# Last layer of a four-layer gated cross-attention stack: new start, wide reciprocals, another sparse order, another bank for the last output

## The chip, the cores and the metric

One Trainium2 chip, one of its cores. The metric is the device time of one execution in microseconds (us), the median of several executions; less is better.

## The reference, cut to what matters

Four layers work on x, two sequences (b = 0, 1) of 512 tokens of width 128. Each layer adds a gated cross-attention to 77 context tokens and then a gated feed-forward block, each behind a layer norm. All is float32. The change lies in the feed-forward block of the last layer, which is the sum of two attentions:

```python
def _dense_branch(X, wqkv, wo):                 # 8 heads of 64, causal, 512 tokens
    Q, K, V = jnp.split(jnp.einsum('bth,hnd->bntd', X, wqkv), 3, axis=-1)
    Q = _rope(Q, pos, 32, 10000.); K = _rope(K, pos, 32, 10000.)   # turns 32 of the 64 columns
    att = where(causal, einsum('bnqd,bnkd->bnqk', Q, K) / sqrt(64), -inf)
    return heads(softmax(att) @ V) @ wo

def _mosa_branch(X, router_w, wqkv, wo):        # 8 heads, each on its own 64 tokens
    scores = einsum('bth,hn->bnt', X, router_w)
    idx = sort(top_k(scores, 64)); gates = sigmoid(scores[idx])
    ...  # the same attention on the 64 picked tokens, times the gate, put back at idx
    return out @ wo
```

The output is x plus a gate times that sum, in both sequences.

## The kernel before, in words

The five engines run one program each, written out by hand; every engine works its own list in order and waits on semaphores. `h[b]` is the normed x of sequence b, with the 128 channels on the partitions. Everything below is in `final_layer`, which each engine has (TensorE from L1134, ScalarE from L1635, VectorE from L2234, GpSimd from L2477, the DMA queue at L464 to L471).

**Dense heads.** Two heads make a pair, so there are eight pairs r = 0 to 7, four for each sequence. `prepare(r)` on TensorE projects queries and keys of a pair (two products of 128x512), ScalarE's `pair(r)` copies them to `QK`, the DMA queue moves the 16-row halves that the rotation swaps from `QK` to `SW` (four transfers), and GpSimd's `rope(r)` makes three instructions of 128x1024 of it. Pair 0 is done otherwise: TensorE also computes the swapped rows as one product with 128 columns of `wd`, and VectorE (`rope_queries`) and GpSimd (`first_keys`) rotate.

**Turns.** Each pair has three turns, by tiles of 128 queries: n = 3r is tile 3, n = 3r + 1 is tile 2, n = 3r + 2 is tiles 0 and 1; so there are `NS` = 24 turns. A turn passes through: `scores(n)` (TensorE), `maxima(n)` (VectorE: adds the causal mask, then takes row maxima), `exps(n)` (ScalarE, which also sums the rows into `dend`), `turn(n)` (TensorE transposes the weights), `turned(n)` (ScalarE copies them back), `weigh(n)` (TensorE, times V), and after the third turn `take(r)` (ScalarE). The scores and the projected pairs share four banks of PSUM by a ring of two places (`RING`, L102): the place of turn n + 2 is that of turn n. The loop of each engine runs over n; TensorE does `scores(n + 1)`, `turn(n)`, `weigh(n - 1)` in iteration n, VectorE `maxima(n + 1)`, ScalarE `turned(n)` and `exps(n + 1)`.

**Row sums.** After a pair's third turn VectorE's `recip(r)` (L2272) takes the reciprocals of the 8 sums of each row, and `widen` (L1765) spreads them to 512 columns (`wide`); TensorE's `spread(r)` transposes these into bank 7, and VectorE's `norm(r)` multiplies the pair's output by them.

**Sparse heads.** They run in between, as steps that all use PSUM bank 7 one after the other; the table `FILL` (L116) says at which of three places of which iteration each step stands: `columns` and `ranks` (which tokens were picked; VectorE's eight rounds of `top` before them clear the eight largest values of each row, eight times), `gather` and `angles` (products with one-hot matrices, which VectorE's `one_hots` builds), `slots`, `swapped`, `qk`, `v`, `scores`, `weights`, `sums`, `out0`, `out1`, `y`. `values(n)` makes V of tile n, and `spread` uses bank 7 too. A step waits in `bank7_free` until the step before it in that order has left the bank. Because an engine works its list in order, a step that waits on TensorE holds up the turns behind it.

**End.** After the loop come `weigh(23)`, the last `spread` and `(1, "y")`: four products of `wod` with the dense outputs and four of `spz` with the sparse ones, in bank 7; then VectorE adds the result to x and the DMA queue stores it.

`keep_clock` (L501) issues products whose result nobody reads; two calls stand at the start of the last layer.

Of the kernel before, what the change touches and what calls it, by code (L numbers as in the profile page):

```python
# [113 lines left out]


FILL = {1: (("values", 4), None, None),  # L116
        2: (("values", 5), None, None),
        3: (("values", 6), None, None),
        4: (("values", 7), None, ("spread", 0)),
        5: ((0, "columns"), None, None),  # L120
        6: ((0, "ranks"), None, None),
        7: (None, None, ("spread", 1)),
        8: ((0, "gather"), (0, "angles"), None),
        9: ((0, "slots"), (0, "swapped"), None),
        10: ((0, "qk"), (0, "v"), ("spread", 2)),
        11: ((0, "scores"), None, None),
        12: ((0, "weights"), (1, "gather"), None),
        13: ((0, "sums"), (1, "angles"), ("spread", 3)),
        14: ((0, "out0"), (0, "out1"), None),
        15: ((0, "y"), None, None),  # L130
        16: ((1, "slots"), (1, "swapped"), ("spread", 4)),
        17: ((1, "qk"), (1, "v"), None),
        18: ((1, "scores"), None, None),
        19: ((1, "weights"), None, ("spread", 5)),
        20: ((1, "sums"), None, None),
        21: ((1, "out0"), (1, "out1"), None),
        22: (None, None, ("spread", 6))}
SPARSE = [f for n in sorted(FILL) for f in FILL[n] if f and f[0] in range(B) and f[1] != "y"]
BANK7 = [("tokens", 1)] + [f for n in sorted(FILL) for f in FILL[n] if f] + [("spread", 7), (1, "y")]
# [128 lines left out]
def build(nc, A, out):  # L268
    with ExitStack() as ctx:
# [227 lines left out]
        def _(pe):  # L497
# [312 lines left out]
            def attention3():  # L810
# [1815 lines left out]
```

## Time and profile before

| what | us |
|---|---|
| median of 3 runs | 535.73 (535.57 to 539.47) |
| the profiled execution, its own time | 533.74 |
| its span, first to last instruction | 531.7 |
| TensorE busy | 459.7 (86%) |
| VectorE busy | 288.7 (54%) |
| ScalarE busy | 231.8 (44%) |
| GpSimd busy | 95.3 (18%) |

Times in the rows count from the start of the span. PE is TensorE, DVE VectorE, ACT ScalarE, POOL GpSimd, SP the DMA queue. A matmul of float32 shows as two records, so one of 512 columns reads as x2. In the timeline, rows that follow one another without a pause are merged, and in square brackets stands how long the engine was idle before the row and what ended it. PEclk is the granted share of TensorE's full clock.

### The profile page before, as it was taken

What the parts mean: (1) busy time and instruction counts of PE and PEld (TensorE: products, weight loads), DVE (VectorE), ACT (ScalarE), POOL (GpSimd) and SP (SyncE); (2) the same over time, 40 slices, a digit from 0 to 9 for tenths busy, and PEclk for the clock granted to TensorE, in tenths of its full rate; (3) what the DMA queues carried; (4) which work ended last, traced back from release to release, by engine and by line L of the source; (5) the groups of instructions that cost most, each with busy time, mean ns of one, the idle gap of its engine ahead of it and who ended that gap; (6) DMA issues with size and microseconds to landing.
All of it is one profiled execution on the core that took longest, in us unless ns stands there. A gap on an engine that the chain in (4) does not pass through costs nothing.

```text
span 531.7 us, 6969 instructions
## 1 busy us (share of the span) xinstructions
PE 459.7 (86%) x2696; PEld 260.1 (49%) x2696; DVE 288.7 (54%) x569; ACT 231.8 (44%) x447; POOL 95.3 (18%) x83
## 2 busy tenths in 40 slices
PE   5889999979998885888789988879896998997886
PEld 3334433645763332777337744323563475455563
DVE  1667765343244445863255645464888376346661
ACT  4455563311323655543443354445674355425460
POOL 3000000231400002441000000020554505042300
PEclk9999999889999997998899999999898899999799
DMA  8500000800000000000000020001110000101000
GB/s 351 225 2 2 1 1 0 304 1 0 1 0 2 0 0 1 1 2 0 0 2 0 1 79 1 0 2 20 20 22 6 15 7 15 20 2 41 1 0 21
DMA packets 4594, 15.54 MB, mean 29 GB/s; under 512 B 1361, under 2 KB 1618, under 8 KB 4050
## 3 DMA queue, kind: packets, MB, share of 16 engines
q1 hardware_dynamic: 4562, 15.10, 8.5%
q8 instruction: 22, 0.36, 0.3%
q14 instruction: 10, 0.08, 0.1%
HBM read 12.73 MB, written 0.52 MB: 25 GB/s over the span
## 4 chain that ended last, share of the span: by engine, by line
PE 64%; DVE 19%; ACT 9%; issue 4%; POOL 1%; DMA 1%; SPq 0%; ACTq 0%; DVEq 0%; POOLq 0%
PE PS L499 57%; DVE mxd L2253 2%; PE PS L1195 2%; PE PS L732 2%; ACT wmoe L1669 2%; ACT xc L1379 2%; DVE mx L1814 1%; DVE wmoe L1807 1%; ACT xc L1380 1%; DVE keys L1961 1%; POOL wmoe L2474 1%; DMA cst<-const_dram 1%; PE PS L570 1%; DVE hp L1759 1%; DVE PS L2246 1%
## 5 line engine op out<-in xcount | busy, mean ns | idle before, releaser
L499 PE MATMUL PS<-PTB,keys 128*64 128x128 f32 (+4 forms) x416 | 47.7, 410 | 0.1
L1669 ACT ACTIVATE wmoe<-PS,mxd 128x512 f32<-128x512 f32 (+3 forms) x64 | 33.0, 525 | 9.0 <-DVE mxd L2253 8.8
L2492 POOL TENSOR_TENSOR den<-den,cst 128x1024 f32<-128x1024 f32 x7 | 17.3, 2468 | 86.7 <-DMA den<-wmoe 86.7
L499 PE MATMUL PS<-keys,PTB 32*128 32x231 f32 (+2 forms) x384 | 29.2, 343 | 3.0 <-DVE keys L1936 1.6
L499 PEld LDWEIGHTS PS<-PTB,keys 128*64 128x64 f32 (+3 forms) x416 | 23.5, 152 | 16.6 <-issue 13.4
L1961 DVE TENSOR_REDUCE keys<-PS 128x9 f32<-128x693 f32 x32 | 26.6, 873 | 9.2 <-PE PS L499 9.2
L1681 ACT COPY PTB<-PS 128x768 f32<-128x768 f32 (+1 forms) x24 | 20.8, 868 | 24.1 <-PE PS L1195 23.9
L2474 POOL TENSOR_TENSOR wmoe<-wmoe,mx 128x616 f32<-128x616 f32 x16 | 19.5, 1216 | 64.6 <-DVE mx L1816 64.6
L499 PE MATMUL PS<-x,cst 128*128 128x512 f32 x32 | 18.6, 681 | 13.5 <-DMA cst<-const_dram 6.0
L499 PE MATMUL PS<-wmoe 64*128 64x512 f32 (+3 forms) x128 | 25.8, 503 | 4.4 <-ACT wmoe L1669 4.4
L499 PEld LDWEIGHTS PS<-keys,PTB 32*128 32x128 f32 (+1 forms) x384 | 20.8, 184 | 17.6 <-issue 12.7
L1195 PE MATMUL PS<-cst,wmoe 128*128 128x128 f32 x160 | 23.0, 284 | 6.8 <-ACT wmoe L1669 6.8
L1504 ACT ACTIVATE PT<-PS 116x512 f32<-116x512 f32 (+1 forms) x32 | 17.4, 598 | 23.5 <-PE PS L499 23.5
L1759 DVE TENSOR_TENSOR hp<-PS,xc 128x512 f32<-128x512 f32 x16 | 11.1, 692 | 29.6 <-ACT xc L1380 29.5
L2253 DVE TENSOR_REDUCE mxd<-PS 128x2 f32<-128x1024 f32 (+3 forms) x32 | 25.6, 822 | 0.8
L1374 ACT ACTIVATE sq<-PS 128x512 f32<-128x512 f32 x16 | 9.6, 597 | 34.3 <-PE PS L499 34.3
L1195 PEld LDWEIGHTS PS<-cst,wmoe 128*128 128x128 f32 x160 | 18.0, 144 | 12.9 <-ACT wmoe L1669 9.4
L1630 ACT ACTIVATE PTB<-PS 128x512 f32<-128x512 f32 x20 | 11.8, 597 | 23.9 <-PE PS L499 23.9
L2482 POOL TENSOR_TENSOR wmoe<-wmoe,cst 128x512 f32<-128x512 f32 x1 | 1.3, 1264 | 109.7 <-ACT wmoe L1643 109.7
L499 PE MATMUL PS<-OT,PTB 128*128 128x512 f32 x40 | 19.6, 600 | 1.3 <-DVE PTB L2113 0.8
L499 PEld LDWEIGHTS PS<-wlate,PTB 128*128 128x128 f32 x128 | 16.7, 191 | 7.2 <-issue 7.2
L2226 DVE SCALAR_TENSOR_TENSOR htok<-PS,rt,htok 128x128 f32<-128x128 f32 x56 | 15.7, 344 | 8.1 <-PE PS L499 8.1
(340 smaller groups left out, 968.9 us busy)
## 6 DMA issues: line engine op xcount, KB each, us to landing
wmoe<-w_dram SPq DMA_DIRECT2D x2, 2048.0 KB, 11.9
den<-wmoe SPq DMA_DIRECT2D x28, 64.0 KB, 2.3
wa<-wa_dram SPq DMA_DIRECT2D x4, 256.0 KB, 6.0
wlate<-ew_dram SPq DMA_DIRECT2D x2, 512.0 KB, 5.4
wd<-wd_dram SPq DMA_DIRECT2D x1, 1024.0 KB, 8.8
wlate<-wm_dram SPq DMA_DIRECT2D x1, 1024.0 KB, 4.8
cst<-const_dram SPq DMA_DIRECT2D x1, 738.0 KB, 7.3
cst<-const_dram SPq DMA_DIRECT2D x1, 670.5 KB, 4.8
```

The costliest lines, as they stand in the source:

```text
L499: return nc.tensor.matmul(o, l, r, start=start, stop=stop, skip_group_check=True)
L1195: last = nc.tensor.transpose(PS[:, 4 + z, c * 128:(c + 1) * 128], PR[n % 2][:, z, c * 128:(c + 1) * 128], ident)
L1504: A_(P0[3 * c + g][0:m, :], PS[0:m, 3 + g, :], ACT.Exp, scale=0.5).then_inc(S("st_exps"), 1)
L1630: A_(PTB[:, 4 + n % 4, :], PS[:, 2 + n % 2, :], ACT.Silu if n < 4 else ACT.Gelu).then_inc(S("ex_act"), 1)
L1669: A_(PR[n % 2][:, z, to:to + (t + 1) * 128], PS[:, ring_banks("turn", n).start + z, to:to + (t + 1) * 128], ACT.Exp, bias=mxd[:, n % 2, k, ...
L1681: nc.scalar.copy(PTR[n % 2][:, :, 0:width], PS[:, 4:6, 0:width]).then_inc(S("d_turned"), 1)
L1759: v.tensor_tensor(h[b], PS[:, centre_bank(i, b), :], xc[:, b, :], ALU.mult).then_inc(S(f"ln_h_{b}"), 1)
L1961: last = v.tensor_reduce(mxn[:, 2 * half + t, :].rearrange("p (g r) -> p g r", r=32)[:, :, 12:15], PS[:, 0:NG, t * 256:t * 256 + GK].rearr ...
L2226: last = v.scalar_tensor_tensor(total, part, rt[:, 9, at:at + 1], total, ALU.mult, ALU.add)
L2253: v.tensor_reduce(mxd[:, n % 2, k, :], both[:, :, to:to + (t + 1) * 128], AX.X, ALU.max, negate=True).then_inc(S("d_max"), 1)
L2474: g.tensor_tensor(tile, tile, mx[:, t % 2, :].unsqueeze(2).to_broadcast([128, 8, SK]), ALU.subtract).then_inc(S("at_pool_diffs"), 1)
L2492: g.tensor_tensor(turned, turned, table("ropes"), ALU.mult).then_inc(S("d_roped"), 1)
```

## The change

**Start.** Both `keep_clock` calls are gone. The wait for the output of the third cross-attention (`st_y_placed`) moves behind the first `prepare`. `prepare(1)` moves up to just behind pair 0, ahead of the layer norm of sequence 1. The swapped rows of pair 0 are computed as two full products with `wswap`, two 128-column blocks of `wd` that nothing else reads, which GpSimd clears and fills earlier in the kernel (behind its wait for `x_ready_0`, before `differences`); VectorE then needs two instructions of 128x512 for them in place of four of 32x512. The token transposes leave `router` for a function of their own, and `scores(0)`, `scores(1)` and `turn(0)` move ahead of V, the router of sequence 1 and the loop, which now begins at n = 1.

**Reciprocals.** `recip` is one reciprocal that reads each sum 64 times and writes the 512 columns; `widen` and `recd` are gone. It moves from iterations n = 3, 6, 9, ... to n = 4, 7, 10, ...

**Order.** `FILL` is another table, `top` runs two rounds in each of n = 1 to 4, the four `one_hots` of sequence 0 stand together at n = 7, and ScalarE's exponential of the sparse scores stands at the end of its iteration (`SOFT`).

**End.** The output of sequence 1 goes to `LAST_BANK`, a bank of the ring: the four sparse products (`last_sparse`) before `turn(23)`, three dense ones before `weigh(23)`, and the last one at the end.

```diff
-FILL = {1: (("values", 4), None, None),
...
-        4: (("values", 7), None, ("spread", 0)),
-        5: ((0, "columns"), None, None),
...
+LAST_BANK = ring_banks("turn", NS - 2).start
+FILL = {2: (("values", 4), None, None),
+        3: (("values", 5), None, None),
+        5: ((0, "columns"), None, ("spread", 0)),
+        6: ((0, "ranks"), ("values", 6), None),
+        7: (("values", 7), None, None),
+        8: ((0, "gather"), None, ("spread", 1)),
...
+        23: (("spread", 6), None, None)}
+SOFT = {11: 0, 17: 1}
...
+        wswap = [wd[:, at:at + 128] for at in (640, 1024)]
...
-                pe.wait_ge(S("st_y_placed"), FIRST["y_placed"] + B)
...
+                def last_sparse():
+
+                    pe.wait_ge(S("sp_taken"), made(1, "out1"))
+                    pe.wait_ge(S("d_exps"), 2 * tiles_done(NS - 2))
+                    for q in range(4):
+                        mm(PS[:, LAST_BANK, :], spz[:, q, :], GT[q], start=(q == 0), stop=False)
+
+                def last_dense(*pairs):
+
+                    for q in pairs:
+                        pe.wait_ge(S("d_normed"), NHD // 2 + q + 1)
+                        last = mm(PS[:, LAST_BANK, :], wod[:, q, :], AVT[:, 1, q, :], start=False, stop=(q == 3))
+                    if q == 3:
+                        last.then_inc(S("last_y"), 1)
...
-                keep_clock(3, 512, 512)
                 pe.wait_ge(S("ln_h_0"), 8)
                 prepare(0)
-                mm(PS[:, 2, :], wd[:, 256:384], h[0]).then_inc(S("d_swapped"), 1)
+                pe.wait_ge(S("st_y_placed"), FIRST["y_placed"] + B)
+                pe.wait_ge(S("pool_set"), POOL_SET["swap"])
+                for j in (1, 0):
+                    mm(PS[:, 2 + j, :], wswap[j], h[0]).then_inc(S("d_swapped"), 1)
+                prepare(1)
                 ln_centre(7, 1)
                 router(0)
                 ln_variance(7, 1)
+                scores(0)
+                tokens(0)
...
-                keep_clock(3, 512, 512)
...
-                for n in range(NS):
+                turn(0)
+                for n in range(1, NS):
...
+                    if n == NS - 1:
+                        last_sparse()
                     turn(n)
...
+                last_dense(0, 1, 2)
                 weigh(NS - 1)
                 filler(("spread", PAIRS - 1))
-                filler((1, "y"))
+                last_dense(3)
...
-                    link(v.reciprocal(recd[:], dend[:, r % 2]))
-                    widen(wide, recd[:], 64).then_inc(S("d_wide"), 1)
+                    v.reciprocal(wide.rearrange("p (t z f) -> p t z f", t=TB, z=2),
+                                 dend[:, r % 2].unsqueeze(3).to_broadcast([128, TB, 2, 64])).then_inc(S("d_shares"), 1)
...
-                    if n % 3 == 0 and n > 0:
+                    if n % 3 == 1 and n > 3:
                         recip(n // 3 - 1)
-                    for k in ((2, 3), (4,), (5,), (6,), (7,))[n] if n < 5 else ():
-                        top(k)
+                    if n <= 4:
+                        top(2 * n - 2)
+                        top(2 * n - 1)
...
-                    if 6 <= n <= 7:
-                        one_hots(0, 2 * n - 12, 2 * n - 11)
+                    if n == 7:
+                        one_hots(0, 0, 1, 2, 3)
```

What stands on TensorE at the start of the last layer, before: the first row makes keep_clock's products, `hp` is h, `wmoe` 128x512 the scores of turn 0, 128x384 of turn 1, L1150 the token transposes, L1195 the transposes of a turn.

```order
L499 MATMUL PS<-cst 128x512 x2
L499 MATMUL PS<-hp,wd 128x512 x3
L499 MATMUL PS<-x,cst 128x512
L499 MATMUL PS<-hp,rw0 8x512
L1150 MATMUL PS<-cst,hp 128x128 x4
L499 MATMUL PS<-sq,cst 128x512
L499 MATMUL PS<-wd,hp 128x512 x2
L499 MATMUL PS<-cst 128x512 x2
L499 MATMUL PS<-wmoe 128x512 x2
L499 MATMUL PS<-wd,hp 128x512 x2
L499 MATMUL PS<-hp,wd 128x512 x2
```

The same place now (L1154 and L1199 are the two kinds of transposes):

```order
L501 MATMUL PS<-hp,wd 128x512 x6
L501 MATMUL PS<-x,cst 128x512
L501 MATMUL PS<-hp,rw0 8x512
L501 MATMUL PS<-sq,cst 128x512
L501 MATMUL PS<-wmoe 128x512 x2
L1154 MATMUL PS<-cst,hp 128x128 x4
L501 MATMUL PS<-wd,hp 128x512 x2
L501 MATMUL PS<-wmoe 128x384 x2
L501 MATMUL PS<-wd,hp 128x512 x2
L501 MATMUL PS<-hp,rw0 8x512
L1154 MATMUL PS<-cst,hp 128x128 x4
L1199 MATMUL PS<-cst,wmoe 128x128 x8
```

Six products with `wd` now open the layer (pair 0, the two swapped ones, pair 1), and the scores of turn 0 stand ahead of the tokens and of V.

What stands on VectorE around iterations 4 and 5, before, from the last round but one of `top`: a round is MAX and MATCH_REPLACE, L2249 or L2246 with L2253 a `maxima`, L2311 to L2315 the step `columns`.

```order
L2290 MAX m<-yb 40x8
L2291 MATCH_REPLACE yb<-m,yb 40x512
L2249 TENSOR_TENSOR PS<-PS,cst 128x4x128
L2253 TENSOR_REDUCE mxd<-PS 128x2 x2
L2290 MAX m<-yb 40x8
L2291 MATCH_REPLACE yb<-m,yb 40x512
L2401 TENSOR_SCALAR yb<-yb 40x512
L2284 TENSOR_TENSOR wmoe<-wmoe,PS 128x512
L2246 TENSOR_TENSOR PS<-PS,cst 128x2x128
L2253 TENSOR_REDUCE mxd<-PS 128x2
L2311 COPY selT<-PS 128x4x8 x2
L2313 MEMSET selT 128x16
```

The same place now, from the `maxima` of turn 5:

```order
L2280 TENSOR_TENSOR PS<-PS,cst 128x4x128
L2284 TENSOR_REDUCE mxd<-PS 128x2 x2
L2307 RECIPROCAL sw<-pool_iota 128x512
L2320 MAX m<-yb 40x8
L2321 MATCH_REPLACE yb<-m,yb 40x512
L2320 MAX m<-yb 40x8
L2321 MATCH_REPLACE yb<-m,yb 40x512
L2435 TENSOR_SCALAR yb<-yb 40x512
L2277 TENSOR_TENSOR PS<-PS,cst 128x2x128
L2284 TENSOR_REDUCE mxd<-PS 128x2
L2341 COPY selT<-PS 128x4x8 x2
L2343 MEMSET selT 128x16
```

Between the `maxima` of turn 5 and the end of the selection (TENSOR_SCALAR) there were one round of `top` and now are the wide reciprocal and two rounds.

What stands on TensorE at the end, before: `cst,sw` is a `spread`, `cst,wmoe` x6 the transposes of turns 22 and 23, `wod` and `rt` the output products.

```order
L499 MATMUL PS<-PTB,keys 64x128 x8
L1222 MATMUL PS<-cst,sw 128x128 x4
L1195 MATMUL PS<-cst,wmoe 128x128 x6
L499 MATMUL PS<-PTB,keys 64x128 x6
L499 MATMUL PS<-PTB,keys 64x256 x2
L499 MATMUL PS<-PTB,keys 64x128 x2
L1222 MATMUL PS<-cst,sw 128x128 x4
L499 MATMUL PS<-wmoe,wod 128x512 x4
L499 MATMUL PS<-sq,rt 128x512 x2
L499 MATMUL PS<-xc,rt 128x512 x2
```

The same place now:

```order
L501 MATMUL PS<-PTB,keys 64x128 x8
L1226 MATMUL PS<-cst,sw 128x128 x4
L501 MATMUL PS<-sq,rt 128x512 x2
L501 MATMUL PS<-xc,rt 128x512 x2
L1199 MATMUL PS<-cst,wmoe 128x128 x6
L501 MATMUL PS<-PTB,keys 64x128 x6
L501 MATMUL PS<-wmoe,wod 128x512 x3
L501 MATMUL PS<-PTB,keys 64x256 x2
L501 MATMUL PS<-PTB,keys 64x128 x2
L1226 MATMUL PS<-cst,sw 128x128 x4
L501 MATMUL PS<-wmoe,wod 128x512
```

Seven of the eight output products stand ahead of the last `weigh`, and the spread of pair 6 stands ahead of all of them.

## Rows read from the trace of the kernel before

**Rows 1.** Stretches (--windows): length, busy PE, PEld, DVE, ACT, POOL, PEclk, DMA

```profile
350.00:374.00 24.00, 20.09 (x66) 7.86 (x64) 13.29 (x21) 12.00 (x24) 5.00 (x3) 1.00 0.07 11
374.00:402.00 28.00, 26.92 (x190) 16.85 (x192) 23.99 (x44) 19.76 (x51) 16.73 (x8) 0.94 0.12 20
402.00:412.00 10.00, 5.32 (x19) 2.13 (x16) 7.71 (x11) 2.81 (x11) 2.58 (x2) 0.82 0.04 7
485.00:504.00 19.00, 14.51 (x123) 10.64 (x124) 13.99 (x17) 9.90 (x25) 8.37 (x3) 0.82 0.11 27
```

**Rows 2.** Groups by shape: VectorE's reciprocals and widen (busy us, mean ns)

```profile
L2277 DVE RECIPROCAL recd<-pool_iota 128x8 f32<-128x8 f32 x8 | 1.6, 195 | 0.6 <-ACT wmoe L1669 0.5
L1977 DVE RECIPROCAL rec<-PS 128x36 f32<-128x36 f32 x8 | 3.0, 376 | 4.1 <-PE PS L597 4.1
L1768 DVE COPY sw<-recd 128x512 f32<-128x512 f32 x8 | 8.0, 998 | 0.3
```

**Rows 3.** Timeline: h of sequence 0, prepare(0) with its neighbours, scores(0), turn(2)

```profile
346.78 0.69 DVE L1759 TENSOR_TENSOR hp<-PS,xc 128x512 f32<-128x512 f32 x1 [0.25 <-ACT xc L1380]
...
350.31 2.74 PE L499 MATMUL PS<-hp,wd 128*128 128x512 f32 x6
...
361.84 1.13 PE L499 MATMUL PS<-wmoe 64*128 64x512 f32 x4
...
381.51 0.82 PE L1195 MATMUL PS<-cst,wmoe 128*128 128x128 f32 x6
```

**Rows 4.** Groups by shape: one maxima (first two), one round of top (last two)

```profile
L2253 DVE TENSOR_REDUCE mxd<-PS 128x2 f32<-128x1024 f32 x8 | 9.8, 1224 | 0.3
L2246 DVE TENSOR_TENSOR PS<-PS,cst 128x256 f32<-128x256 f32 x16 | 6.9, 430 | 18.8 <-PE PS L499 18.8
L2290 DVE MAX8 m<-yb 40x8 f32<-40x512 f32 x8 | 5.4, 680 | 3.7 <-ACT yb L1648 3.7
L2291 DVE MATCH_REPLACE8 yb<-m,yb 40x512 f32<-40x512 f32 x8 | 5.3, 668 | 0.0
```

**Rows 5.** Timeline, VectorE and GpSimd side by side at 488

```profile
487.91 2.72 POOL L2492 TENSOR_TENSOR den<-den,cst 128x1024 f32<-128x1024 f32 x1 [16.71 <-DMA den<-wmoe]
488.46 3.26 DVE L2344 TENSOR_TENSOR OT<-OT,wa 32x1024 f32<-32x1024 f32 x1
490.60 3.34 POOL L2493 TENSOR_TENSOR wmoe<-wmoe,cst 128x1024 f32<-128x1024 f32 x1
```

**Rows 6.** Timeline, from ScalarE's copy of a pair to GpSimd's first rope instruction

```profile
459.26 0.60 ACT L1643 ACTIVATE wmoe<-PS 128x512 f32<-128x512 f32 x1 [0.20 <-PE PS L499]
...
464.10 2.36 POOL L2492 TENSOR_TENSOR den<-den,cst 128x1024 f32<-128x1024 f32 x1 [15.46 <-DMA den<-wmoe]
```

**Rows 7.** Timeline: columns, scores(9), gather(0), scores(10), gather(1), scores(14)

```profile
395.93 0.59 DVE L2315 TENSOR_TENSOR selT<-selT 128x16 f32<-128x16 f32 x3
...
409.33 2.08 PE L499 MATMUL PS<-wmoe 64*128 64x512 f32 x4 [4.39 <-ACT wmoe L1669]
...
411.34 5.62 PE L499 MATMUL PS<-PT,htok 128*128 128x512 f32 x8
...
422.09 0.92 PE L499 MATMUL PS<-wmoe 64*128 64x384 f32 x4
...
444.68 3.60 PE L499 MATMUL PS<-PTB,htok 128*128 128x512 f32 x8
...
449.01 0.93 PE L499 MATMUL PS<-wmoe 64*128 64x128 f32 x8
```

**Rows 8.** Timeline, the end: scores(23), turn(23), first output product, the add

```profile
512.48 0.93 PE L499 MATMUL PS<-wmoe 64*128 64x128 f32 x8
...
517.10 0.87 PE L1195 MATMUL PS<-cst,wmoe 128*128 128x128 f32 x6 [1.28 <-ACT wmoe L1669]
...
521.32 3.67 PE L499 MATMUL PS<-wmoe,wod 128*128 128x512 f32 x8 [1.01 <-DVE wmoe L2284]
...
528.47 0.75 DVE L2374 SCALAR_TENSOR_TENSOR x<-PS,tg,x 128x512 f32<-128x512 f32 x1 [7.29 <-PE PS L499]
```

More of the change, by code:

```diff
@@ L112, in ring_banks @@
     return slice(at, at + 2)
-FILL = {1: (("values", 4), None, None),
-        2: (("values", 5), None, None),
-        3: (("values", 6), None, None),
-        4: (("values", 7), None, ("spread", 0)),
-        5: ((0, "columns"), None, None),
[L121 to L126, printed above, removed]
-        12: ((0, "weights"), (1, "gather"), None),
[L128 to L137, printed above, removed]
+LAST_BANK = ring_banks("turn", NS - 2).start
[5 more added lines that the diff above has]
+        8: ((0, "gather"), None, ("spread", 1)),
+        9: ((0, "angles"), None, (0, "swapped")),
+        10: ((0, "qk"), (0, "slots"), (0, "v")),
+        11: ((0, "scores"), None, ("spread", 2)),
+        12: ((0, "weights"), (1, "gather"), None),
+        13: ((0, "sums"), (1, "angles"), None),
+        14: ((0, "out0"), ("spread", 3), None),
+        15: ((0, "out1"), (1, "swapped"), None),
+        16: ((1, "qk"), (1, "v"), None),
+        17: ((1, "scores"), None, ("spread", 4)),
+        18: ((1, "weights"), (0, "y"), None),
+        19: ((1, "slots"), (1, "sums"), None),
+        20: ((1, "out0"), None, ("spread", 5)),
+        21: ((1, "out1"), None, None),
+        23: (("spread", 6), None, None)}
+SOFT = {11: 0, 17: 1}
 SPARSE = [f for n in sorted(FILL) for f in FILL[n] if f and f[0] in range(B) and f[1] != "y"]
-BANK7 = [("tokens", 1)] + [f for n in sorted(FILL) for f in FILL[n] if f] + [("spread", 7), (1, "y")]
+BANK7 = [("tokens", 1)] + [f for n in sorted(FILL) for f in FILL[n] if f] + [("spread", 7)]
 def fill(n, k):
@@ L1719, in final_layer @@
                 pair(0)
-                norm(7, 1)
+                pair(1)
+                ln_squares(7, 1)
                 act.wait_ge(S("sp_cleared"), 1)
                 router(0)
+                ln_root(7, 1)
+                tokens(0)
                 values(1, 0, 7)
+                exps(0)
                 values(0, 1, 6)
                 values(2, 2, 6)
-                exps(0)
+                exps(1)
                 values(3, 3, 7)
-                pair(1)
                 router(1)
-                for n in range(NS):
+                tokens(1)
+                turned(0)
+                for n in range(1, NS):
                     filler(fill(n, 0))
@@ L2386, in final_layer @@
                 rope_queries()
+                maxima(0)
                 ln_scale(7, 1)
-                maxima(0)
-                for n in range(2):
-                    top(n)
-                for n in range(NS):
+                maxima(1)
+                for n in range(1, NS):
                     if n + 1 < NS:
@@ L2546, in _ @@
             g.memset(mxn3, 0.0).then_inc(S("l3_set"), 1)
+            arrived(pool, "wd")
+            for j in range(2):
+                g.memset(wswap[j], 0.0).then_inc(S("pool_set"), 1)
+            pool.wait_ge(S("pool_set"), POOL_SET["cleared"])
+            for j in range(2):
+                g.tensor_copy(wswap[j].rearrange("p (z w) -> p z w", z=2)[:, :, 0:ROT],
+                              wd[:, 256 + 64 * j:320 + 64 * j].rearrange("p (z w) -> p z w", z=2)).then_inc(S("pool_set"), 1)
             differences()
```

60 lines of the change are left out of this document (29 added, 31 removed).

## The prediction

> **What bounds the kernel now.** I read the page first: TensorE 86% busy, VectorE 54%, so over the whole span TensorE bounds it. The change touches only the last layer, so the stretches came next [rows 1]. There the two engines are close: from 374 to 402 TensorE is busy for 26.9 of 28 us and VectorE for 24.0. Between 402 and 412, and between 485 and 504, TensorE has 4.7 and 4.5 us without work, and its granted share falls to 0.82 in both: part of the stretch ran at 1.2 instead of 2.4 GHz. So the last layer is a chain of two engines that wait for each other, and what VectorE does between two `maxima` decides as soon as it is longer than TensorE's iteration. Then came the groups by shape, for the prices [rows 2, 4], and the timeline where VectorE and GpSimd overlap [rows 5, 6]. I compare the two kernels at points where the same work is done, always in the clock of the profiled span.
>
> **The reciprocal.** This is the part on which all hangs. Removed in each of 8 pairs: a reciprocal of 8 columns (195 ns) and a `widen` (998 ns on average), together 1.19 us. Added: a reciprocal of 512 columns, a size that the trace doesn't show. It shows 8 columns in 195 ns and 36 in 376 ns [rows 2]: 181 ns for 28 columns, 6.5 ns each. The first is read from SBUF, the second from PSUM, so that a part of the 181 ns may be the other source; I take 6.2. Then 512 columns cost 0.195 + 504 x 0.0062 = 3.3 us, 2.1 us more than now, 17 us over eight pairs. The bounds: at the rate of `MAX8`, which also goes once over 512 columns in 0.68 us [rows 4], it would be 0.5 us less than now; at 6.5 ns, 3.5 us. I take 3.3, since two lengths of the same instruction are nearer than another instruction.
>
> The Trainium skill ("VectorE: DVE Perf Modes", section "First, the fixed hardware budget") says that the reciprocal runs as an iterative divide with a repeat count of 8; at the 0.96 GHz of that page this would be about 4.3 us for 512 columns, an estimate from the page. The rows disagree: 6.5 ns are about 6 cycles of that clock. By the page each of the five places where a reciprocal decides would be 1 us later, and the sum 5 us higher.
>
> **Start, up to turn(2).** `h[0]` is ready at 347.5, and `prepare(0)` starts only at 350.3, behind a wait and two `keep_clock` products [rows 3]. A product of 512 columns takes 0.86 us (three in 2.74 with the last one's drain). Now `prepare(0)`, the two swapped products and `prepare(1)` follow from 347.5 to about 352.7, and the centring of sequence 1 starts there, as before. The gain is that VectorE and GpSimd have the swapped rows 2.5 us sooner, two instructions of 0.7 us in place of four, and that the scores stand ahead of the tokens and V: `scores(0)` starts at about 355.3 instead of 361.8. Behind it TensorE waits some 1.4 us for the exponentials of turn 0 and 1 us for the copies of V. `prepare(1)` being earlier, its four transfers and GpSimd's `rope(1)` end at about 365; the queue has nothing else, and GpSimd's fill of `wswap` lies in a pause of the second layer. The split of `router` and the place of the sparse exponential move only work that this walk counts where it now stands. `turn(2)` starts at 372.6 by this walk, with the same work done as at 381.5 before: 8.9 us won.
>
> **Backlog on VectorE, up to scores(10).** The rounds of `top` start at about 368.6 as before, since they wait for the router of sequence 1 and now also for `maxima(2)`. From there VectorE has no pause: a `maxima` of about 1.65 us (0.43 + 1.22) and two rounds of 1.5 us (0.68 + 0.67 + the load between and two links) in each of n = 1 to 4 [rows 4], and at n = 4 the reciprocal of 3.3. The selection is done at about 389.6; `columns` on TensorE stands ahead of `turn(5)` and waits for it from 385.5. Then comes a collision. Pair 3 is copied at about 384.4 to 385.6, and GpSimd starts `rope` 4.2 us after such a copy [rows 6] and then works for three instructions of 2.36 us, until 396.9. `columns` ends with three small additions of two SBUF tiles each, one linked to the next, from 391.8. Rows 5 show what that costs: at 488.46 VectorE's instruction with two SBUF tiles takes 3.26 us, until just after GpSimd's ended (490.63), and GpSimd's next one takes 3.34 instead of 2.36, until VectorE is through: they take turns. So each of the three additions waits for one of GpSimd's, and `columns` ends at 397.3; before, it ended at 396.5 in a pause of GpSimd's [rows 7]. The spread behind it and `turn(6)` follow; with some 1.5 us for a clock that has fallen in these two waits of 4 and 5 us, `scores(8)` starts at 403.7. `recip(1)` and four one-hots keep `gather(0)` until 412.5 (411.3 before, then at the low clock: 5.62 us against 3.60 of the other gather [rows 7]). `scores(10)` starts at 418.1. Before, it started at 422.1 with `angles` done, which now comes later: 3.5 us of TensorE, so the point to compare with is 418.6. Of the 8.9 us won, 8.4 are given back.
>
> **Up to scores(14).** Here one wait decides. `spread(2)` needs `recip(2)`, which stands behind the rope of the sparse heads and the one-hots of the slots, and the sparse scores need VectorE behind `maxima(12)`: 1.9 us. Then GpSimd's `rope(5)` meets the subtraction of the sparse softmax and a one-hot, two SBUF tiles each: 3.4 us more until `norm(2)` frees bank 7, and TensorE waits 4.9 us at `weights`. `scores(14)` starts at 453.7 instead of 449.0 [rows 7]; the same work took 30.4 us and now takes 35.6: 5.2 lost.
>
> **Up to scores(23).** Before, the rope of the second sequence's sparse heads met GpSimd's at 488 [rows 5], and that stretch lost 4.5 us of pauses and ran partly at the low clock [rows 1]. In the new order the sparse rope comes about 10 us ahead of GpSimd's, so this goes; new are 1.7 us at `spread(3)` and 1.9 at `spread(5)`, both behind a reciprocal. I get 58.7 us for this stretch in place of 63.5: 4.8 won.
>
> **End.** From `scores(23)` to the add it was 16.0 us, and the output products take 7.15 of that [rows 8]. Now seven of them lie ahead of the last `weigh`; but `spread(6)` stands ahead of `last_sparse` and `turn(23)` and waits for `recip(6)`, which starts only behind `maxima(23)`: TensorE waits 2.7 us, and the four sparse products, which would have filled a pause of 1.3 us before, now delay `turn(23)`. `recip(7)` ends at about the time of its spread. I get 17.5 us: 1.5 lost.
>
> **Sum.** -8.9 + 8.4 + 5.2 - 4.8 + 1.5 = +1.4 us. To this comes the clock at three places where TensorE now waits for 2.5 to 4.9 us ahead of long products (`gather(0)`, `gather(1)`, `last_sparse`): a gather lost 2.0 us to it [rows 7], so 0 to 6 us; I take 2.8. And at n = 17 a subtraction starts within 0.2 us of GpSimd's rope and may wait 2.4 us for it: I take 0.8. Together +5.0 us. Against the profiled execution's own 533.74 this is 538.7 (span 531.7 + 5.0, and 2.0 around it); the median of the runs lies 2.0 above that execution, so the forecast for the median is 535.7 + 5.0 = 540.7.
>
> **The rivals.**
> *The wide reciprocal is cheap.* At 0.7 us VectorE loses 21 us against my sum (8 x 2.6). `columns` would be through before `rope(3)` starts, 7.5 us sooner, and `gather(0)` no longer late, 11.6 us up to `scores(10)`; 5.5 at `norm(2)`, 3.6 at the two spreads, 3.5 at the end, and the waits that let the clock fall go too (3.6): 540.7 - 27.8, about 513. For it: VectorE works through 512 columns in 0.7 us for everything else. Against it: two lengths of the same instruction. Chance 0.08.
> *The collision at columns doesn't happen*, because the selection is done 2 us sooner or pair 3 comes 6 us later than I walk it; also if the small additions slip through between GpSimd's instructions. Then `columns` ends at 392.2, 5 us are kept, and the time is about 536, or 532 if the one at `norm(2)` fails too. For it: in the trace `columns` ran in a pause. Against it: rope and `columns` now both hang on `maxima(5)`, 7 and 9 us behind it. Chance 0.22, two thirds of it within 1%, a third faster.
> *The start loses its clock.* Without `keep_clock` the two waits at the start come while TensorE has half its work; the stretch from 374, behind a wait of 2 us, was granted less than full speed [rows 1]. If turns 0 to 2 run at 1.2 GHz, `turn(2)` comes 3 to 4 us later, all of it ahead of VectorE's backlog: 544 to 545. Chance 0.15. The Trainium skill ("TensorE: Matmul & The Clock Gate", section "What's actually happening") speaks for this one: the low clock is the default, and activity releases it. The trace agrees in that the low stretches lie behind pauses.
>
> **How the numbers follow.** My own case has 0.55, with a range of its own from 535 to 547; its middle lies close to the 1% (5.4 us) that a measurement of this kernel can tell from no change, so I count 0.29 of it as slower and 0.26 as within. With the third rival at 0.15 slower, the second at 0.15 within and 0.07 faster, and the first at 0.08 faster, this gives 0.15 faster, 0.41 within, 0.44 slower. For the range I leave out the cheap reciprocal (0.08) and the far end of the clock: 528 to 549.
>
> **What would show it.** Right: L2307 `RECIPROCAL` at about 3.3 us, eight of them; `turn(2)` some 9 us sooner than 381.5; TensorE waiting at `columns` (L1240) and at the first spread (L1226), with L2345 stretched over GpSimd's instructions; a wait of over 2 us at `spread(6)`; a granted share under 0.95 after 385. Wrong: a reciprocal under 2 us; `columns` in a pause of GpSimd's; `scores(14)` sooner than 449.

## The result and the profile after

| what | before | after |
|---|---|---|
| median, us | 536.66 (4 runs, 535.57 to 539.47) | 543.15 (4 runs, 541.9 to 547.05) |
| ratio to before, 95% interval | | 1.0126 (1.0081 to 1.0171) |
| the profiled execution, its span, us | 533.74, 531.7 | 544.07, 542.0 |
| VectorE busy, us | 288.7 | 303.5 |
| TensorE busy, us; mean granted clock | 459.7; 0.964 | 466.1; 0.946 |

Forecast were 540.7 us (528 to 549) and, as the likeliest of the three, slower by over 1%. Here and below medians are over all runs of a kernel and ratios over the undisturbed ones alone, so the two can stand a little apart.

`h[0]` is ready at 350.32 here and was at 346.78 [rows 3]. Ahead of it the two kernels do the same work but for GpSimd's fill of `wswap`, and in the profiled executions of the kernels below it lies anywhere from 346.7 to 350.5; so I count from that row. From there to the add it was 181.7 us [rows 3, 8] and is 188.5: 6.8 more.

The timeline after, at the points of the forecast's walk:

```profile
350.32 0.69 DVE L1796 TENSOR_TENSOR hp<-PS,xc 128x512 f32<-128x512 f32 x1 [0.25 <-ACT xc L1406]
...
359.35 1.13 PE L501 MATMUL PS<-wmoe 64*128 64x512 f32 x4
...
376.89 0.82 PE L1199 MATMUL PS<-cst,wmoe 128*128 128x128 f32 x6
...
393.51 0.62 PE L1240 MATMUL PS<-cst,yb 40*128 40x40 f32 x4 [3.69 <-DVE yb L2435]
...
393.85 2.36 POOL L2526 TENSOR_TENSOR den<-den,cst 128x1024 f32<-128x1024 f32 x1 [6.90 <-DMA den<-wmoe]
...
395.47 3.29 DVE L2345 TENSOR_TENSOR selT<-selT 128x16 f32<-128x16 f32 x3
...
396.16 2.35 POOL L2527 TENSOR_TENSOR wmoe<-wmoe,cst 128x1024 f32<-128x1024 f32 x1
...
398.59 2.38 POOL L2529 TENSOR_TENSOR wmoe<-wmoe,den 128x1024 f32<-128x1024 f32 x1
398.81 1.11 PE L1226 MATMUL PS<-cst,sw 128*128 128x128 f32 x4 [1.73 <-DVE selT L2345]
...
415.34 5.37 PE L501 MATMUL PS<-PT,htok 128*128 128x512 f32 x8 [1.94 <-DVE PT L2327]
...
422.69 0.92 PE L501 MATMUL PS<-wmoe 64*128 64x384 f32 x4
...
446.00 2.35 POOL L2526 TENSOR_TENSOR den<-den,cst 128x1024 f32<-128x1024 f32 x1 [21.64 <-DMA den<-wmoe]
446.44 2.45 DVE L2383 TENSOR_TENSOR yb<-yb,sps 64x512 f32<-64x512 f32 x1
...
448.82 2.82 DVE L2327 TENSOR_TENSOR PTB<-cst,selT 128x512 f32<-128x512 f32 x1
...
452.30 1.06 PE L1277 MATMUL PS<-cst,att 64*64 64x64 f32 x8 [5.04 <-DVE wmoe L2314]
...
455.05 4.72 PE L501 MATMUL PS<-PTB,htok 128*128 128x512 f32 x8
...
460.49 0.93 PE L501 MATMUL PS<-wmoe 64*128 64x128 f32 x8
...
520.91 0.93 PE L501 MATMUL PS<-wmoe 64*128 64x128 f32 x8
...
527.07 0.63 PE L1226 MATMUL PS<-cst,sw 128*128 128x128 f32 x4 [2.76 <-DVE sw L2307]
...
538.84 0.75 DVE L2408 SCALAR_TENSOR_TENSOR x<-PS,tg,x 128x512 f32<-128x512 f32 x1 [1.22 <-PE PS L501]
```

`scores(0)` (359.35) and `turn(2)` (376.89) answer to [rows 3], `gather(0)` (415.34), `scores(10)`, `gather(1)` (455.05) and `scores(14)` to [rows 7], `scores(23)` (520.91) and the add (538.84) to [rows 8]. To be seen: `turn(2)` comes 8.2 us sooner after `h[0]`; `columns` waits 3.69 us for the selection; its three small additions take 3.29 us where they took 0.59 [rows 7], beside GpSimd's instructions (the first 0.77, until GpSimd's first ends, the second 2.27, until its second ends, the third 0.17); then 5.04 us at `weights`, behind a subtraction and a one-hot that lie over GpSimd's pair 5; and 2.76 at the last spread but one. Where instructions of VectorE and of GpSimd lie over each other and one waits for the other, I call it a meeting.

The group of the wide reciprocal, and stretches after (columns as in [rows 1]):

```profile
L2307 DVE RECIPROCAL sw<-pool_iota 128x512 f32<-128x512 f32 x8 | 26.7, 3340 | 0.0
```

```profile
350.32:375.32 25.00, 23.07 (x90) 9.69 (x91) 14.02 (x22) 16.20 (x36) 10.08 (x5) 1.00 0.07 11
...
395.32:410.32 15.00, 13.27 (x76) 8.27 (x74) 8.14 (x13) 6.83 (x15) 5.57 (x3) 0.64 0.00 1
...
445.32:460.32 15.00, 9.53 (x40) 5.56 (x40) 9.09 (x10) 4.09 (x9) 7.78 (x3) 0.77 0.01 2
```

The start runs at the full clock (1.00). From 395 to 410, behind the waits of 3.69 and 1.73 us, 0.64 was granted, that is more than half of it at 1.2 GHz; around the wait of 5.04 us it was 0.77.

### The profile page after: what moved, and what is told of

It is laid out like the page before. It is cut to its first block, busy times and chain, and to the rows that moved or that the text cites. A ratio compares the mean times of both kernels' runs of the same rounds, so it can differ in the third digit from the quotient of the medians.

```text
span 542.0 us, 6953 instructions
## 1 busy us (share of the span) xinstructions
PE 466.1 (86%) x2690; PEld 263.1 (49%) x2690; DVE 303.5 (56%) x559; ACT 232.1 (43%) x447; POOL 95.3 (18%) x87
## 4 chain that ended last, share of the span: by engine, by line
PE 61%; DVE 23%; ACT 8%; issue 5%; POOL 1%; DMA 1%; SPq 0%; DVEq 0%; ACTq 0%; POOLq 0%
PE PS L501 54%; DVE sw L2307 4%; PE PS L1199 2%; DVE mxd L2284 2%; PE PS L734 1%; ACT xc L1405 1%; ACT xc L1406 1%; DVE keys L1992 1%; DVE mx L1845 1%; DVE wmoe L1838 1%; DVE hp L1796 1%; PE PS L572 1%; DMA cst<-const_dram 1%; DVE yb L2321 1%; PE PS L1226 1%
## 5 line engine op out<-in xcount | busy, mean ns | idle before, releaser
L501 PE MATMUL PS<-keys,PTB 32*128 32x231 f32 (+2 forms) x384 | 30.3, 355 | 3.0 <-DVE keys L1967 1.6
L1796 DVE TENSOR_TENSOR hp<-PS,xc 128x512 f32<-128x512 f32 x16 | 11.1, 691 | 30.9 <-ACT xc L1406 30.9
L501 PE MATMUL PS<-wmoe 64*128 64x512 f32 (+3 forms) x128 | 25.2, 492 | 2.4 <-ACT wmoe L1697 2.4
L2307 DVE RECIPROCAL sw<-pool_iota 128x512 f32<-128x512 f32 x8 | 26.7, 3340 | 0.0
L1199 PE MATMUL PS<-cst,wmoe 128*128 128x128 f32 x160 | 24.6, 298 | 1.6 <-ACT wmoe L1697 1.2
L1199 PEld LDWEIGHTS PS<-cst,wmoe 128*128 128x128 f32 x160 | 19.7, 153 | 7.4 <-issue 4.7
```

What stands on the lines that cost most here:

```text
L501: return nc.tensor.matmul(o, l, r, start=start, stop=stop, skip_group_check=True)
L1199: last = nc.tensor.transpose(PS[:, 4 + z, c * 128:(c + 1) * 128], PR[n % 2][:, z, c * 128:(c + 1) * 128], ident)
L1796: v.tensor_tensor(h[b], PS[:, centre_bank(i, b), :], xc[:, b, :], ALU.mult).then_inc(S(f"ln_h_{b}"), 1)
L2307: v.reciprocal(wide.rearrange("p (t z f) -> p t z f", t=TB, z=2), dend[:, r % 2].unsqueeze(3).to_broadcast([128, TB, 2, 64])).then_inc(S(" ...
```

## The experiments

What a kernel lies below or above another is the difference of their medians; the interval of the changed kernel alone is 2.4 us to either side. "Narrow" is the reciprocal of 8 columns with a spreading copy behind it, "wide" that of 512.

| kernel | median, us | ratio to before, 95% interval |
|---|---|---|
| narrow reciprocal again | 516.75 | 0.962 (0.959 to 0.966) |
| the wide reciprocal alone in the kernel before | 543.59 | 1.011 (1.006 to 1.016) |
| pair 3 of GpSimd waits for columns | 537.84 | 1.003 (1.000 to 1.006) |
| spread of pair 6 behind turn(23) | 541.43 | 1.008 (1.004 to 1.011) |
| narrow, without the spreading copy | 518.27 | 0.965 (0.961 to 0.969) |
| the new start alone | 532.35 | 0.991 (0.987 to 0.995) |
| products in two waits | 534.74 | 0.996 (0.994 to 0.999) |
| pairs 3 and 5 wait, spread later | 527.92 | 0.984 (0.980 to 0.988) |
| pair 5 of GpSimd waits for norm(2) | 536.13 | 0.995 (0.992 to 0.999) |
| narrow, the spreading copy on ScalarE | 520.61 | 0.972 (0.970 to 0.975) |

**The reciprocal undone.**

```diff
...
-                    v.reciprocal(wide.rearrange("p (t z f) -> p t z f", t=TB, z=2),
-                                 dend[:, r % 2].unsqueeze(3).to_broadcast([128, TB, 2, 64])).then_inc(S("d_shares"), 1)
+                    link(v.reciprocal(recd[:], dend[:, r % 2]))
+                    widen(wide, recd[:], 64).then_inc(S("d_shares"), 1)
```

> The changed kernel with one thing undone: the reciprocal is again one of 8 columns and a spreading copy of 512 (1.2 us together in the trace of before) in place of the wide one, at the same places of the new order. My theory: the wide one takes 3.34 us in the trace of the change, 2.15 us more in each of eight pairs, and lies on the path wherever VectorE is waited for (the selection, the gather, norm(2), spread(3), spread(5), spread(6)), as priced for the first rival at 0.7 us: 27.8 us for 2.6 us a pair, so about 22 us for 2.15. Time 521 us (516 to 527), ratio to the kernel before 0.96 to 0.98. Rival: TensorE's own work takes over as soon as VectorE is a little faster, and only the waits that the trace shows at spread(0), spread(3), spread(5) and spread(6) go (about 7 us): 536 us, ratio 1.00. Second rival: VectorE's extra time lies in its pauses, under 2 us gained.

516.75 us: 26.4 below the changed kernel and 3.8% faster than the kernel before. The theory stands. Groups and timeline of this kernel:

```profile
L1806 DVE COPY sw<-recd 128x512 f32<-128x512 f32 x8 | 3.4, 427 | 0.3
L2314 DVE RECIPROCAL recd<-pool_iota 128x8 f32<-128x8 f32 x8 | 1.5, 192 | 0.0
```

```profile
389.23 0.59 DVE L2352 TENSOR_TENSOR selT<-selT 128x16 f32<-128x16 f32 x3
...
390.24 2.36 POOL L2533 TENSOR_TENSOR den<-den,cst 128x1024 f32<-128x1024 f32 x1 [6.89 <-DMA den<-wmoe]
...
432.62 0.63 PE L1278 MATMUL PS<-cst,att 64*64 64x64 f32 x8 [0.92 <-DVE wmoe L2321]
```

Both are done in 0.62 us, not the 1.19 of [rows 2], so the wide one costs 2.7 us more, 21.8 over eight pairs. `columns` is through 0.4 us before GpSimd starts, and TensorE waits 0.92 us at `weights`. Against the changed kernel this one is 11.1 us ahead at `scores(10)`, 18.5 at `scores(14)`, 22.5 at `scores(23)` and 25.2 at the add, each counted from `h[0]`.

**The wide reciprocal alone**, in the kernel before, the same edit the other way round.

> The kernel before with one thing of the change alone: the reciprocal and the spreading copy become the wide reciprocal, at their old places. Theory (VectorE is on the path in most pairs in the old order too): 8 x 2.15 = 17 us, of which the places behind which TensorE waited for nothing hide about half: 8 to 14 us slower, 545 to 551 us, ratio 1.015 to 1.026; then the other parts of the change together gain some 2 to 7 us. Rival: in the old order it is hidden beside TensorE's work (VectorE is busy for 54% of the span): under 3 us, ratio below 1.006, and then it is the new order that loses the time.

543.59 us, 1.1% above before: less than the 545 to 551 of the theory, more than the rival's 3 us. So the same instruction costs 1% in the old order and 5% (543.15 over 516.75) in the new one. Counted from `h[0]`, the old order loses 0.2 us by it up to `scores(14)`, 3.1 from there to `scores(23)` and 4.3 at the end. One reason, from the timeline of this kernel and then of the kernel before:

```profile
385.60 2.36 POOL L2492 TENSOR_TENSOR den<-den,cst 128x1024 f32<-128x1024 f32 x1 [5.51 <-DMA den<-wmoe]
...
386.51 3.34 DVE L2277 RECIPROCAL sw<-pool_iota 128x512 f32<-128x512 f32 x1
...
387.91 2.36 POOL L2493 TENSOR_TENSOR wmoe<-wmoe,cst 128x1024 f32<-128x1024 f32 x1
```

```profile
384.51 2.37 POOL L2492 TENSOR_TENSOR den<-den,cst 128x1024 f32<-128x1024 f32 x1 [5.45 <-DMA den<-wmoe]
...
385.69 1.48 DVE L1768 COPY sw<-recd 128x512 f32<-128x512 f32 x1
...
428.43 0.43 DVE L1768 COPY sw<-recd 128x512 f32<-128x512 f32 x1
```

The wide reciprocal runs beside GpSimd at its full 3.34 us. The spreading copy doesn't: three of eight in the kernel before took 1.48 to 2.29 us over GpSimd's rotation, and 0.43 elsewhere. So the wide one adds only 17 us to VectorE's work there (26.7 less 9.6 [rows 2]) and not 21.8. The other reason, two meetings that the wide reciprocal brings about in the new order, is in the next runs. The Trainium skill ("SBUF — State Buffer", section "Who interferes with whom") says that a copy in a two-port mode and an instruction with two SBUF inputs contend with GpSimd, that one with a single SBUF input outside those modes doesn't, and that who issues first keeps the ports for the whole instruction. These rows agree.

**Pair 3 waits for columns.** GpSimd, ahead of `rope(3)`:

```diff
+                    if r == 3:
+                        pool.wait_ge(S("sp_taken"), made(0, "columns"))
```

> The changed kernel, but GpSimd's rotation of pair 3 waits until VectorE has finished the step columns, so that the two no longer overlap there. Theory: the three small additions fall from 3.29 us to about 0.6, the spread behind them, turn(6) and everything up to gather(0) comes 2.7 us sooner, and about 2 to 3 us of it stay to the end: 540.5 us (539 to 542), ratio to before 1.006 to 1.010. Rival: gather(0) hangs on VectorE's own list (recip(1) and four one-hots) and TensorE only waits longer there: the additions get short and the time stays at 543. Third: pair 3 comes late now, scores(9) waits for it, and the time grows by up to 3 us.

537.84 us, 5.3 below the changed kernel, twice what was expected. Timeline:

```profile
395.24 0.59 DVE L2345 TENSOR_TENSOR selT<-selT 128x16 f32<-128x16 f32 x3
395.91 2.36 POOL L2528 TENSOR_TENSOR den<-den,cst 128x1024 f32<-128x1024 f32 x1 [9.21 <-DVE selT L2345]
...
411.61 3.67 PE L501 MATMUL PS<-PT,htok 128*128 128x512 f32 x8 [1.94 <-DVE PT L2327]
```

The additions take 0.59 us, and besides the wait of 1.73 us at the first spread is gone. `gather(0)` takes 3.67 in place of 5.37, but that is not owed to the meeting alone: in the run with all three below, pair 3 waits in the same way, and `gather(0)` takes 5.37 there (at 411.58, behind the same wait of 1.94).

**The spread of pair 6 later**: `23: (("spread", 6), None, None)` becomes `23: (None, ("spread", 6), None)`.

> The changed kernel, but the spread of pair 6 stands behind turn(23) instead of ahead of the sparse output products and turn(23). Theory: the wait of 2.76 us for recip(6) at that spread goes, the four sparse products and turn(23) come 2 to 2.7 us sooner, and the end gains 1.5 to 2.7 us: 541 us, ratio to before 1.007 to 1.010. Rival: the end then hangs on recip(7), which comes behind recip(6) and norm(6) on VectorE, and TensorE waits at the last spread instead: 543 us, unchanged.

541.43 us, 1.7 below: as the theory has it, though the intervals of the two overlap. The timeline bears it out: that spread waits for nothing, and from `scores(23)` to the add it is 15.2 us in place of 17.9.

```profile
517.85 0.93 PE L501 MATMUL PS<-wmoe 64*128 64x128 f32 x8
...
525.38 0.60 PE L1226 MATMUL PS<-cst,sw 128*128 128x128 f32 x4
...
533.03 0.75 DVE L2408 SCALAR_TENSOR_TENSOR x<-PS,tg,x 128x512 f32<-128x512 f32 x1 [1.22 <-PE PS L501]
```

**No spreading copy at all.**

```diff
-                        last = nc.tensor.transpose(PS[:, 7, t * 128:(t + 1) * 128], wide[:, t * 128:(t + 1) * 128], ident)
+                        for z in range(2):
+                            last = mm(PS[64 * z:64 * z + 64, 7, t * 128:(t + 1) * 128],
+                                                       recd[:, t, z:z + 1].to_broadcast([128, 64]), ident)
...
```

> The kernel with the narrow reciprocal (516.75 us), and without the spreading copy too: TensorE reads each of the 8 reciprocals 64 times as the weights of eight products with the identity, in place of four transposes of the spread copy. VectorE loses another 1.0 us in each pair; TensorE's spread goes from 4 transposes in 0.66 us to 16 records of 64 x 128, at the 0.073 us that a record of that size takes in weigh about 1.2 us, so 0.5 us more in each pair (4.3 us over eight). Theory: with the narrow reciprocal TensorE waits only some 7 us in all for VectorE, in nine places, so the two nearly cancel: 515 us (511 to 519), ratio to the kernel before 0.955 to 0.968. Rival: VectorE still sets the time and all 8 us come off: 509 us. Second rival: TensorE sets it now and its 4.3 us show: 521 us.

518.27 us: they cancel, though both are smaller than expected. The copy takes 0.43 us in this order and not 1.0, and the sixteen records take 1.04 to 1.09 us in place of 0.66. **The copy on ScalarE**, in the same kernel: the copy of `recd` to `wide` moves behind `take` in ScalarE's loop, and one more stands ahead of its last `take`.

> The kernel with the narrow reciprocal (516.75 us), with the spreading copy on ScalarE: VectorE loses 1.0 us in each pair and TensorE is left as it was, ScalarE gets a copy of 128x512 (0.58 us by its other copies of that size) behind its exponentials. Theory: with the copy gone and 4.3 us more for TensorE the time was the same within 1.5 us, so VectorE's 8 us are worth 2 to 3 us there: 514 us (512 to 516.5). Rival: ScalarE's copy stands in its list ahead of the next turned copy and costs what VectorE gains: 516 to 519.

520.61 us, a miss. Both kernels reach `scores(23)` 148.2 to 148.3 us after `h[0]`, as the narrow one does (148.1): up to there nothing is gained. On ScalarE the copy of pair 6 then stands behind the exponentials of turn 23, and TensorE waits 2.08 us for it; the four sparse products behind it run partly at the low clock (0.58 granted; 3.34 us for the first two of them, 1.88 in the changed kernel). The two make up most of the 3.9 us by which it lies above the narrow kernel:

```profile
500.61 0.91 PE L1227 MATMUL PS<-cst,sw 128*128 128x128 f32 x4 [2.08 <-ACT sw L1717]
```

So once the reciprocal is narrow, 0.43 us less on VectorE in each pair gains nothing.

**The new start alone**: the new start in the kernel before, with two rounds of `top` to an iteration, and with the old table, reciprocals and end.

> The kernel before with the new start alone (the wait moved, full swapped products, pair 1 first, scores ahead of V, and the rounds of the selection two to an iteration, which that order of the work needs), and with the old table, the old narrow reciprocal with its spreading copy at its old places, and the old end. Theory: turn(2) comes 8 us sooner, as the trace of the change shows, and since with the narrow reciprocal VectorE has room, 4 to 8 us of it stay: 530 us (527 to 532), ratio 0.985 to 0.993; the new table and the new end then account for the rest of the 19 us that the kernel with the narrow reciprocal is ahead of the kernel before. Rival: the selection sets the time there and the start gives nothing (534 to 537). Second rival: the start gives nearly all of the 19 us (517 to 521).

532.35 us, 4.2 below before: half of what it wins at `turn(2)` stays. With the narrow reciprocal the new table and the new end then give the other 15.6 us; no run tells these two apart.

**Products in two waits.**

```diff
+                        keep_clock(7, 512, 512, 512, 512)
                         pe.wait_ge(S("sp_selected"), 1)
...
+                        if b == 0:
+                            keep_clock(7, 512, 512)
                         pe.wait_ge(S(f"sp_G{b}"), TB)
```

> The changed kernel with products that nobody reads put into two waits of TensorE: four of 512 columns (0.86 us each) ahead of the transposes of columns, which wait 3.69 us, and two ahead of the first gather, which waits 1.94 us. Nothing else is moved, so what it shows is the clock alone. Theory: the stretch from 393.5 to 406 and the gather run at the full clock: scores(7) 1.13 us in place of 1.65, turn(6) 0.9 for 1.9, values(6) 1.13 for 1.92, gather(0) 3.7 for 5.37, about 4 us in all, most of it on the path: 540 us (538.5 to 541.5), ratio to before 1.002 to 1.009. Rival: the clock falls all the same, because of the waits that are left, or the lost products' time lies where VectorE is waited for: 543 to 544.

534.74 us, 8.4 below the changed kernel: faster than either case. The timeline showed why; it wasn't the clock alone:

```profile
397.29 1.11 PE L1226 MATMUL PS<-cst,sw 128*128 128x128 f32 x4 [3.33 <-DVE selT L2348]
...
443.15 0.68 DVE L2386 TENSOR_TENSOR yb<-yb,sps 64x512 f32<-64x512 f32 x1
...
443.81 2.84 POOL L2529 TENSOR_TENSOR den<-den,cst 128x1024 f32<-128x1024 f32 x1 [21.39 <-DMA den<-wmoe]
...
445.09 0.63 PE L1280 MATMUL PS<-cst,att 64*64 64x64 f32 x8 [0.93 <-DVE wmoe L2317]
```

The products fill the wait at `columns`, but then TensorE waits 3.33 us at the first spread, where it waited 1.73, and runs at the low clock behind that. Counted from `h[0]`, this kernel is only 2.2 us ahead of the changed one at `scores(10)`. But at norm(2) VectorE's subtraction now starts 0.66 us before GpSimd, not 0.44 after it (446.44 and 446.00 above), and the wait at `weights` falls from 5.04 to 0.93. **Pair 5 waits for norm(2)** takes that meeting away by itself:

```diff
+                    if r == 5:
+                        pool.wait_ge(S("d_normed"), 3)
```

> The changed kernel with its wide reciprocals, but GpSimd's rotation of pair 5 waits for norm(2), so that it no longer meets the subtraction and the one-hot on VectorE. In the kernel with the products in TensorE's waits this meeting was missed by 0.7 us (the subtraction began at 443.15, GpSimd at 443.81), and TensorE's wait at weights was 0.93 us in place of 5.04. Theory: that one meeting is worth 4 us by itself and some 1 to 1.5 more by the clock of the gather behind it (4.72 us in place of 3.60): 5 to 6 us, 537.5 us (536 to 539), ratio to before 1.000 to 1.006; then most of the 8.4 us that those products gained was this meeting and not the clock. Rival: the clock at columns and the first gather is worth the 8.4 us, and this gives 2 us or less: 541 to 543. If the parts add up, this one, pair 3 (5.3) and the spread (1.7) make the 15.2 us that the three gave together.

536.13 us, 7.0 below the changed kernel; its runs lie from 528 to 540. Timeline:

```profile
446.99 0.63 PE L1277 MATMUL PS<-cst,att 64*64 64x64 f32 x8 [1.13 <-DVE wmoe L2314]
...
448.48 3.60 PE L501 MATMUL PS<-PTB,htok 128*128 128x512 f32 x8
```

3.9 us less wait and 1.1 less in `gather(1)`; and `scores(16)`, behind the next spread, takes 0.92 us at the full clock where it took 1.59 with 0.57 granted. Counted from `h[0]`, this execution is 8.4 us ahead of the changed kernel's at the add, that of the kernel with the products 7.9: the meeting, not the first clock loss, made most of those 8.4 us.

**All three** (pair 3, pair 5, the spread):

> The changed kernel with its wide reciprocals, but without the two overlaps of VectorE and GpSimd and without the early spread: GpSimd's pair 3 waits for columns, its pair 5 for norm(2), and the spread of pair 6 stands behind turn(23). Theory: the single steps add up: 5.3 us for pair 3 and 1.7 for the spread (measured), and at norm(2) the subtraction of 2.45 us and the one-hot of 2.82 go back to 0.68 each, 3.9 us: 543.2 - 10.9 = 532 us (529 to 535), ratio 0.988 to 0.998; what is then left of the distance to the narrow reciprocal (516.75), 15 us, is VectorE's longer list itself. Rival: once one of these waits goes, the next one takes its place, and the sum is less than its parts: 536 to 538 us.

527.92 us, 15.2 below the changed kernel, and better than the 529 to 535 of the theory, which had the meeting at norm(2) at 3.9 us. By the medians the parts give 5.3 + 7.0 + 1.7 = 14.0, by the profiled executions, from `h[0]` to the add, 6.0 + 8.4 + 2.9 = 17.3 against 14.6: they add up as nearly as these runs can tell. Of the 11.2 us that are left to the narrow reciprocal, 6.6 are waits for VectorE that stay: 3.69 us at `columns`, 1.94 at `gather(0)` and 2.8 at `spread(3)` and `spread(5)`, where the narrow kernel waits 1.0, nothing and 0.8. The low clock at `gather(0)` is another 1.7; the rest is not split.

**The reciprocal by itself**: ten instructions behind the last addition of the kernel before.

> The kernel before with ten VectorE instructions behind its last addition, whose results go nowhere: reciprocals of 8, 64, 128, 256 and 512 columns that lie side by side in SBUF, one of 512 that reads 8 numbers 64 times each, one of 512 from SBUF to PSUM and one back, and copies of 512 by repetition and side by side. Theory: a reciprocal takes about 0.15 us and 6.25 ns a column whatever the way of reading: 0.20, 0.55, 0.95, 1.75 and 3.34 us, 3.34 with the repetition, 3.3 to 3.5 with PSUM; the repeating copy 1.0 us, the plain one 0.3 to 0.6. Rival: the repetition (64 reads of one number) is what makes 3.34 us, as it may make the 1.0 us of the spreading copy, and the plain 512 columns take 0.7 us.

Groups by shape of that kernel; L2414 is the one that reads 8 numbers 64 times each, L2418 the copy that does so:

```profile
L2416 DVE RECIPROCAL PS<-cst 128x512 f32<-128x512 f32 x1 | 3.4, 3361 | 0.0
L2417 DVE RECIPROCAL sw<-PS 128x512 f32<-128x512 f32 x1 | 3.4, 3357 | 0.0
L2413 DVE RECIPROCAL sw<-cst 128x512 f32<-128x512 f32 x1 | 3.4, 3353 | 0.0
L2414 DVE RECIPROCAL sw<-cst 128x512 f32<-128x512 f32 x1 | 3.4, 3353 | 0.0
...
L2413 DVE RECIPROCAL sw<-cst 128x64 f32<-128x64 f32 x1 | 0.6, 554 | 0.0
...
L2418 DVE COPY sw<-cst 128x512 f32<-128x512 f32 x1 | 0.4, 426 | 0.0
L2413 DVE RECIPROCAL sw<-cst 128x8 f32<-128x8 f32 x1 | 0.2, 203 | 0.0
```

From 8 to 512 columns it is 3150 ns for 504 columns, 6.25 ns each, whatever the source, the goal or the repetition. The rival falls, and so does the 1.0 us for the copy: that was the mean of [rows 2] with its meetings.

## Why the prediction was right, and where its steps were off

The cause was right: the wide reciprocal loses more than the rest of the change wins, 26.4 us against 19 that the narrow kernel is ahead of the kernel before. By steps, counted from `h[0]`:

| step | forecast, us | measured, us |
|---|---|---|
| start, up to turn(2) | -8.9 | -8.2 |
| up to scores(10) | +8.4 | +8.7 |
| up to scores(14) | +5.2 | +7.4 |
| up to scores(23) | -4.8 | -3.0 |
| end | +1.5 | +1.9 |
| clock, and the race at n = 17 | +2.8 and +0.8 | in the rows above |
| sum | +5.0 | +6.8 |

*The reciprocal.* 3.3 forecast, 3.34 measured. "2.1 us more" was short: [rows 2] give a mean of 998 ns for the copy, and that mean holds three meetings with GpSimd; alone it is 0.43, so it is 2.7 more. The Trainium skill ("VectorE: DVE Perf Modes", section "First, the fixed hardware budget") has a repeat count of 8, from which 4.3 us had been estimated. The trace disagrees: 3.34 us here, 6.25 ns a column in the run of sizes.

*Start.* Right to 0.7 us; the waits there are 1.08 us for the exponentials and 0.81 behind two copies. The rival of a lost clock falls: 1.00 was granted.

*Up to scores(10).* Right in sum by luck, since two misses cancelled. In the clock of before (3.54 us less) the selection was done at 389.8, forecast 389.6. The three additions met GpSimd, but not one instruction for each: they ended at 395.2 in that clock, not 397.3, so the meeting itself cost 2.7 us and not 5. The low clock behind it cost more than the 1.5 that I took: from `columns` to `scores(8)` it is 13.3 us, and 8.5 in the narrow kernel, which runs partly at the low clock there too; 1.73 of the difference are the wait at the first spread, and some 3 are the clock, an estimate from these rows. Undoing the meeting gave 5.3 us, where its rival had been priced at 5.

*Up to scores(14).* The mis-sized step: mechanism and wait were as forecast (5.04 against 4.9), but the low clock around it belongs to it (`gather(1)` 4.72 in place of 3.60 [rows 7]), and it goes on to the next spread. I took 5.2 and put the clock into a sum of its own; the runs showed 7.4, and 7.0 by undoing the meeting alone. At the three places of that sum the clock cost just the 2.8 that I took: 1.7 at `gather(0)`, 1.1 at `gather(1)`, nothing at `last_sparse`. What the sum left out is the low clock behind `spread(3)`, and what the one behind `columns` took beyond 1.5.

*Up to scores(23).* The meeting at 488 [rows 5] is gone, as forecast. New are 1.38 and 1.40 us at `spread(3)` and `spread(5)` (1.7 and 1.9 forecast), and the low clock behind the first. The race at n = 17 was won by 0.3 us (the subtraction began at 495.73 and took 0.68, GpSimd began at 496.02), so the 0.8 that I took for it was not lost.

*End.* 2.76 us of wait at `spread(6)`, forecast 2.7.

*The first rival's price* was 27.8 us for a reciprocal of 0.7 us, 11.6 of them up to `scores(10)`. The narrow one, 0.62 us, gave 26.4, 11.1 of it up to `scores(10)`: the walk was sound, only the premise of a cheap reciprocal was false. What was said for it, that everything else takes 0.7 us for 512 columns, passed over the copy's 998 ns in [rows 2].

## What to carry to other kernels

Look for the price of an instruction at its new size before merging two: VectorE's reciprocal costs 6.25 ns for every column it writes, so it belongs on the 8 distinct numbers, with a copy behind it. A new order is worth what the engine that the others wait for leaves over, here VectorE, though TensorE is the busier one: the same order was 3.8% faster or 1.3% slower than the old one with 0.6 or 3.3 us in each of eight pairs. And a group's mean hides meetings with another engine: look at the single rows, since here a start half a microsecond earlier or later decided who waited.

## What the runs showed of the hardware

The two meetings of VectorE and GpSimd cost more than the 2.7 and 3.9 us by which they lengthened VectorE's instructions: 5.3 and 7.0 us by the medians, with the wait of TensorE behind each and the low clock behind that wait. Products that nobody reads, put into two waits, moved a later start of VectorE ahead of GpSimd's, so that such a test tells of the clock alone only where no race lies behind it. And a reciprocal of one SBUF input ran beside GpSimd undisturbed, where the spreading copy of the same width waited up to 1.9 us.
